# Two quantized convolutions on 8 cores: how maxima over partitions are taken, and when the second weights are prepared

## What was changed

The reduction over partitions on GpSimd (`partition_all_reduce`) is replaced, at all four places, by this: VectorE multiplies the 128 x 128 identity by the column of partial maxima, TensorE multiplies the result by a matrix of ones, so that each partition gets all 128 values in a row, and VectorE takes the maximum of that row. The identity is a new input; it is read at the start, and again at the end of the first convolution, because its place in SBUF is used in between. The second weights and the core's own slice of them are read at the start on ScalarE's DMA queue and quantized right after the first weights. Their slice lies in the last ring slot, and not any more in the slot of the first image, so that this slot is reloaded in turn. Warm-up products of TensorE: two behind each of seven counts of `range_found` near the end of x in place of fifteen behind the last but one piece.

```diff
-W2_STEPS, W2_SCALED, W2_ROUNDED, UNITS = 2, 5, 6, 8
-WARM = 15
+UNITS = 4
+WARM, WARM_FROM = 2, B - TAILS + TAILS * TAIL - 7
...
-        w_own = ring[:, slot_b(0), 0:9 * OC].rearrange("p (t o) -> p t o", t=9)
+        w_own = early[:, 16 * P:16 * P + 9 * OC].rearrange("p (t o) -> p t o", t=9)
...
         def _(sp):
                 elif j == SLOTS - 1:
-                    sp.wait_ge(w_ready, 1)
+                    sp.wait_ge(w_ready, 1 + BH)
...
-            sp.dma_start(w2_raw, w2.rearrange("p t o -> p (t o)")).then_inc(w_loaded[1], 16)
...
-                if p == 1:
-                    sp.wait_ge(stored[slot_b(0)], 16)
-                    sp.wait_ge(aggregated, 1)
-                    sp.dma_start(w_own, w2_own).then_inc(w_loaded[2], 16)
-                elif p > 1:
+                if p > 0:
                     next_x(p - 1)
-                if p == W2_ROUNDED + BH + 1:
-                    sp.wait_ge(w_ready, 1 + BH)
-                    next_x(0)
             next_x(B - SLOTS - 1)
+            sp.wait_ge(shared_done, B * CH)
+            sp.dma_start(ident, diagonal).then_inc(ident_loaded, 16)
...
         def _(pool):
-            pool.wait_ge(part_max, 1)
-            nc.gpsimd.partition_all_reduce(w_range[:, 0:1], w_part[:, 0:1], P, RMAX).then_inc(all_max, 1)
-            pool.wait_ge(part_max, 2)
-            nc.gpsimd.partition_all_reduce(v("x_range"), v("x_part"), P, RMAX).then_inc(all_max, 1)
+            nc.gpsimd.memset(ones, 1.0).then_inc(ones_ready, 1)
...
-                if (p, c) == (W2_STEPS - 1, 0):
-                    pool.wait_ge(part_max, 3)
-                    nc.gpsimd.partition_all_reduce(w_range[:, 1:2], w_part[:, 1:2], P, RMAX).then_inc(all_max, 1)
-            pool.wait_ge(part_max, 4)
-            nc.gpsimd.partition_all_reduce(v("z_range"), v("z_part"), P, RMAX).then_inc(all_max, 1)
+            pool.wait_ge(shared_done, B * CH)
+            nc.gpsimd.memset(ones, 1.0).then_inc(ones_ready, 1)
...
         def _(pe):
+            def fold(k):
+                pe.wait_ge(spots_ready, k + 1)
+                pe.matmul(psum[:, SPARE, 0:P], ones, spots, start=True, stop=True).then_inc(folded, 1)
+
+            pe.wait_ge(ones_ready, 1)
+            fold(0)
+            fold(1)
             pe.wait_ge(w_ready, 1)
             pe.wait_ge(cleared, 1)
-            pe.wait_ge(range_found, B - TAILS + TAILS * TAIL - 1)
-            for _ in range(WARM):
-                pe.matmul(psum[:, SPARE, 0:CN], w1_t[:, 0, :], w1_t[:].rearrange("p k o -> p (k o)")[:, 0:CN],
-                          start=True, stop=True)
+            for piece in range(WARM_FROM, B - TAILS + TAILS * TAIL):
+                pe.wait_ge(range_found, piece)
+                for _ in range(WARM):
+                    pe.matmul(psum[:, SPARE, 0:CN], w1_t[:, 0, :], w1_t[:].rearrange("p k o -> p (k o)")[:, 0:CN],
+                              start=True, stop=True)
+            fold(2)
...
         def _(act):
             act.dma_start(pars[:], par).then_inc(par_loaded[0], 16)
+            act.dma_start(ident, diagonal).then_inc(ident_loaded, 16)
             act.dma_start(sign_rows, gamma1_rows).then_inc(par_loaded[1], 16)
+            act.dma_start(w2_raw, w2.rearrange("p t o -> p (t o)")).then_inc(w_loaded[1], 16)
+            act.dma_start(w_own, w2_own).then_inc(w_loaded[2], 16)
...
-                    elif g == 1:
-                        act.wait_ge(part_max, 3)
...
         def _(dve):
+            def max_of_all(k, whole, part):
+                dve.wait_ge(ident_loaded, 16 * (1 + k // 3))
+                nc.vector.tensor_scalar(spots, ident, part, None, ALU.mult).then_inc(spots_ready, 1)
+                dve.wait_ge(folded, k + 1)
+                link(nc.vector.tensor_reduce(whole, psum[:, SPARE, 0:P], AX.X, ALU.max))
...
             nc.vector.tensor_copy(products[:, SHARED_ROW * P:], taps[:, 1]).then_inc(w_ready, 1)
+            w_range_of(1, w2_raw)
+            w_rate_of(1)
+            dve.wait_ge(w_scaled, 2)
+            dve.wait_ge(cleared, 2)
+            for k in range(BH):
+                round_w2(k)
             for a in range(EARLY, B - TAILS):
                 find_range(a)
...
-            nc.vector.tensor_reduce(v("x_part"), x_max, AX.X, ALU.max).then_inc(part_max, 1)
-            dve.wait_ge(all_max, 2)
+            link(nc.vector.tensor_reduce(v("x_part"), x_max, AX.X, ALU.max))
+            max_of_all(2, v("x_range"), v("x_part"))
...
-            w_range_of(1, w2_raw)
...
-            nc.vector.tensor_scalar(v("z_part"), v("above"), v("scale1"), pars[:, 1:2],
-                                    ALU.mult, ALU.add).then_inc(part_max, 1)
-            link(shift_of(0, pars[:, 1:2]))
-            dve.wait_ge(all_max, 4)
+            link_later(shift_of(0, pars[:, 1:2]))
+            link(nc.vector.tensor_scalar(v("z_part"), v("above"), v("scale1"), pars[:, 1:2], ALU.mult, ALU.add))
+            max_of_all(3, v("z_range"), v("z_part"))
```

More of the change, by code:

```diff
@@ L12 @@
 F16 = mybir.dt.float16
-RMAX = bass.bass_isa.ReduceOp.max
 CORES = 8
@@ L133, in build_program @@
     same_channel = given("same_channel", (P, P + 3 * POS))
+    diagonal = given("diagonal", (P, P))
     out = nc.dram_tensor("out", (P, B * N2), F32, kind="ExternalOutput").ap()
@@ L182, in build_program @@
         stats2 = u_room[:, P + 6 * POS:P + 6 * POS + 6 * B].rearrange("p (b s) -> p b s", s=6)
+        fold_room = u_room[:, P + 6 * POS + 6 * B:4 * P + 6 * POS + 6 * B]
+        ident, ones, spots = (fold_room[:, k * P:(k + 1) * P] for k in range(3))
         triples = sb("triples", [P, B, 3], F32)
@@ L217, in build_program @@
         range_found = sem("range_found")
-        part_max = sem("part_max")
-        all_max = sem("all_max")
+        ident_loaded = sem("ident_loaded")
+        ones_ready = sem("ones_ready")
+        spots_ready = sem("spots_ready")
+        folded = sem("folded")
         w_rate = sem("w_rate")
@@ L463, in _ @@
                     mm.then_inc(own_done, 1)
-            pe.wait_ge(w_ready, 1 + BH)
             pe.wait_ge(combined, B * CH)
+            pe.wait_ge(ones_ready, 2)
+            fold(3)
             for r in range(B):
@@ L493, in _ @@
             nc.scalar.activation(w_raw, w_raw, ACT.Identity, bias=v("magic"), scale=w_steps[:, 0:1]).then_inc(w_scaled, 1)
+            act.wait_ge(w_loaded[2], 16)
+            act.wait_ge(w_rate, 2)
+            nc.scalar.activation(w_own, w_own, ACT.Identity, bias=v("magic"),
+                                 scale=w_steps[:, 1:2]).then_inc(w_scaled, 1)
             def scale(p, rows):
@@ L582, in _ @@
             link(nc.vector.memset(triples[:], 1.0))
+            def max_of_all(k, whole, part):
[3 more added lines that the diff above has]
+                link(nc.vector.tensor_reduce(whole, psum[:, SPARE, 0:P], AX.X, ALU.max))
             def w_range_of(n, weights):
                 dve.wait_ge(w_loaded[n], 16)
-                nc.vector.tensor_reduce(w_part[:, n:n + 1], weights, AX.X, ALU.max,
-                                        apply_absolute_value=True).then_inc(part_max, 1)
+                link(nc.vector.tensor_reduce(w_part[:, n:n + 1], weights, AX.X, ALU.max, apply_absolute_value=True))
+                max_of_all(n, w_range[:, n:n + 1], w_part[:, n:n + 1])
             def w_steps_of(n):
@@ L603, in _, with w_rate_of, round_w2 @@
             link(nc.vector.tensor_scalar(sign_rows, sign_rows, 2.0, -1.0, ALU.mult, ALU.add))
[L604 to L608, removed]
+            def w_rate_of(n):
+                add_tiny, invert, times_levels = w_steps_of(n)
+                link(add_tiny())
+                link(invert())
+                times_levels()
+            w_rate_of(0)
+            def round_w2(k):
+                nc.vector.tensor_scalar(w2_t[:, :, k:k + 3, k, :], w_own.rearrange("p (y x) o -> p y x o", y=3),
+                                        MAGIC, None, ALU.subtract).then_inc(w_ready, 1)
             def find_range(a):
@@ L658, in unit_steps @@
                         lambda: nc.vector.tensor_tensor(v("unit_gamma"), v("unit"), gamma, ALU.mult))
[L660 to L666, removed]
             def add_rows(p, h, lo, hi):
@@ L755, in _ @@
                     add_half(p + 1, c // 2)
[L757 to L766, removed]
+                if c == 0 and UNITS <= p < UNITS + 4:
                     dve.wait_ge(step, links[0])
@@ L863 @@
                         "gamma1_rows": gamma1_rows, "par": np.ascontiguousarray(par),
-                        "x_own": np.ascontiguousarray(x_own), "same_channel": same_channel})
+                        "x_own": np.ascontiguousarray(x_own), "same_channel": same_channel,
+                        "diagonal": np.eye(P, dtype=np.float32)})
     nc = bacc.Bacc("TRN2", target_bir_lowering=False, num_devices=CORES)
```

## The computation

```python
def quant(x):                        # one step for the whole tensor
    s = max(abs(x)) + 1e-12
    return round(x / s * 127) / 127 * s

def qconv(x, w): return conv3x3(quant(x), quant(w), padding=1)

out = qconv(x, w1)
out = relu(bn(out, gamma1, beta1))   # batch statistics per channel
out = qconv(out, w2)
out = bn(out, gamma2, beta2)
return relu(out + x)
```

## Baseline

| | |
|---|---|
| time, median of 3 runs | 627.23 us (lowest 627.01) |
| the profiled execution: its own time / span of its slowest core | 630.98 / 629.2 us |
| TensorE, VectorE, ScalarE, GpSimd busy | 63%, 84%, 63%, 44% of the span |
| chain that ended last: TensorE / DMA / VectorE / issue | 48% / 27% / 13% / 5% |
| DMA rate in most slices of the load of x | 337 to 343 GB/s |
| range search of one whole image on VectorE | 3416 ns |
| load of x and its maximum, then first convolution, then the rest | to about 163, 495 and 629 us |

### Its profile

One profiled execution on the slowest core, in us unless ns is written; L12 is line 12 of the kernel. 1 busy time (PEld: TensorE's weight loads), 2 busy tenths in 40 slices (PEclk: granted clock), 3 DMA queues, 4 the chain that ended last, 5 costly groups with the idle time before them and its releaser, 6 DMA issues.

```text
span 629.2 us, 11177 instructions; the slowest of 8 cores (622.8 to 629.2 us)
## 1 busy us (share of the span) xinstructions
PE 396.5 (63%) x4471; PEld 314.5 (50%) x4471; DVE 530.9 (84%) x871; ACT 394.2 (63%) x299; POOL 274.0 (44%) x305
## 2 busy tenths in 40 slices
PE   0000000000492999999989999999999478898620
PEld 0000000000272888888778888888888345555410
DVE  1599866778672899999899999999999999999576
ACT  0000000000372899999799999999996299998636
POOL 2000000000142898989799898998988200000000
PEclk9999999999886999999999999999999779999965
DMA  8999999999120399999999998000000189999989
GB/s 252 331 337 339 340 338 339 343 343 328 58 103 0 146 244 308 337 318 330 325 323 315 326 319 299 7 3 2 1 3 1 61 301 330 340 340 337 334 291 339
DMA packets 17908, 153.05 MB, mean 243 GB/s; under 512 B 2112, under 2 KB 3008, under 8 KB 6848
## 3 DMA queue, kind: packets, MB, share of 16 engines
q1 hardware_dynamic: 17424, 151.68, 72.3%
q10 hardware_dynamic: 432, 0.66, 0.4%
HBM read 117.00 MB, written 35.32 MB: 242 GB/s over the span
## 4 chain that ended last, share of the span: by engine, by line
PE 48%; DMA 27%; DVE 13%; issue 5%; ACT 4%; POOL 2%; SPq 0%; ACTq 0%; another core or an unknown queue 0%; POOLq 0%; DVEq 0%
PE psum L455 19%; DMA ring<-x 18%; PE psum L408 15%; DMA ring<-y_spill 5%; DVE q L811 5%; PE psum L405 4%; PE psum L406 4%; PE psum L437 3%; DMA ring<-gamma_rows 3%; ACT ring L562 2%; DVE ring L612 2%; ACT ring L554 2%; PE psum L443 1%; DVE ring L789 1%; DVE u L793 1%
## 5 line engine op out<-in xcount | busy, mean ns | idle before, releaser
L500 ACT ACTIVATE ring<-ring,numbers 128x1680 f32<-128x1680 f32 (+1 forms) x64 | 107.8, 1687 | 141.2 <-DVE numbers L650 138.2
L455 PE MATMUL psum<-q,w_t 128*128 128x196 f16 x1432 | 148.0, 251 | 13.1 <-DVE tops L701 13.1
L373 POOL TENSOR_TENSOR ring<-ring 128x392 f32<-128x392 f32 x128 | 134.4, 1050 | 47.2 <-ACT ring L527 39.9
L701 DVE CUSTOM_DVE_ANT_0 ring<-psum,ring 128x784 f32<-128x784 f32 x128 | 122.7, 958 | 32.8 <-POOL ring L373 17.9
L455 PEld LDWEIGHTS psum<-q,w_t 128*128 128x128 f16 x1432 | 126.6, 97 | 14.2 <-DVE tops L701 13.8
L708 DVE BATCH_NORM_STATS2 ring<-ring 128x6 f32<-128x392 f32 x256 | 131.2, 552 | 0.0
L612 DVE TENSOR_REDUCE ring<-ring 128x1 f32<-128x3136 f32 x29 | 98.3, 3416 | 23.2 <-DMA ring<-x 23.2
L527 ACT COPY ring<-psum 128x588 f32<-128x588 f32 (+1 forms) x128 | 91.0, 711 | 38.9 <-PE psum L437 15.5
L510 ACT ACTIVATE q<-ring,numbers 128x1456 f16<-128x1456 f32 (+1 forms) x61 | 107.4, 1760 | 0.0
L398 PE MATMUL psum<-w_t 128*128 128x392 f16 x15 | 4.7, 500 | 161.7 <-DVE ring L643 161.7
L475 PE MATMUL psum<-q,w_t 128*32 128x392 f16 x1536 | 80.5, 357 | 28.0 <-DVE q L811 24.2
(11 more groups left out here) (94 smaller groups left out, 465.5 us busy)
## 6 DMA issues: line engine op xcount, KB each, us to landing
ring<-x SPq DMA_DIRECT2D x47, 1568.0 KB, 33.5
y_spill<-ring SPq DMA_DIRECT2D x18, 1568.0 KB, 16.2
ring<-y_spill SPq DMA_DIRECT2D x18, 1568.0 KB, 21.7
out<-ring SPq DMA_DIRECT2D x14, 392.0 KB, 3.9
ring<-x SPq DMA_DIRECT2D x12, 392.0 KB, 24.5
ring<-x_own SPq DMA_DIRECT2D x3, 1568.0 KB, 38.4
ring<-x_own SPq DMA_DIRECT2D x1, 980.0 KB, 34.2
w_t<-x_own SPq DMA_DIRECT2D x1, 588.0 KB, 9.1
```

Of the source, the lines that this page charges most:

```text
L373: op = nc.gpsimd.tensor_tensor(here[:, 0:2], here[:, 2:4], here[:, 4:5].broadcast_to([P, 2, CN2]), ALU.add)
L455: mm = pe.matmul(bank, w1_t[:, ODD_ROW * row + 5 * k + weight, :], rows(c, row + 2 * k)[:, :, AT_COL[at_col]:AT_COL[at_col] + W2], start=( ...
L500: nc.scalar.activation(here, here, ACT.Identity, bias=v("magic"), scale=v("x_steps")).then_inc(scaled, 1)
L701: nc.vector.tensor_tensor_reduce(y1_chunk(g), own_psum[:, g % 2], shared[:, g % 2, 0:4], 1.0, LOWEST, ALU.add, ALU.max, tops[:, g:g + 1]). ...
```

## Timing with the edit

The edit saved 2.3% of the run time.

The changed kernel takes 613.42 us (median of 4 runs) against 627.33 us before (median of 4): ratio 0.9766, 95% interval 0.9733 to 0.9798. The medians differ by 13.9 us, and by the ratio the changed kernel is 2.3% faster. On a second chip the same two kernels gave 613.61 and 630.43 us, 16.8 us apart, ratio 0.9731 (0.9678 to 0.9783). A ratio is taken from runs in the fast state alone, while a median may also hold a slow one, so the two differ a little.

A forecast was written before the change was run, and what follows sets the result against it. The prediction took GpSimd to bound the kernel where the change acts. Its sum was 627.2 - 11.3 - 4 - 2.5 + 2.2 + 1 + 1 = 613.6 us; with a smoother ramp it forecast 612.0, between 606 and 618.

The forecast's parts named there:

- The stop in the early chunk: Early chunk of the first convolution: GpSimd's idle gaps around a maximum over partitions go; about 11.3 us gained.
- The stop behind the maximum of x: Start of the first convolution: GpSimd's 7.36 us of idleness after the maximum of x goes; about 4 us gained.
- The wait for the image that is read again: Stall of 3.03 us on a reloaded image goes, its ring slot being reloaded about eight images earlier; 2.5 us counted.
- The added load: Load of x: second weights, their slice and the diagonal add 0.73 MB at 340 GB/s; 2.2 us lost.
- The folds: Maxima of x and z: scaling, product and reduction, 1.0 us, replace 0.47 us each; 1 us lost for both together.
- The lower clock at the start: First chunks: the spread warm-up may leave TensorE at its lower clock; 1 us held against the change.
- a smoother ramp of TensorE: Outside the sum: a smoother ramp without a second idle stretch of TensorE may bring 1 to 2 us more.
- the plain sum: The forecast's terms added to 627.2 us, without the smoother ramp: 613.6 us.
- The strongest way to slower: GpSimd gaps belong to its ordinary instructions and stay; only added load and folds remain, 630.4 us; chance of slower 0.03.

## Review

### Why the prediction was right

The main cause of the 13.9 us is one reduction over partitions on GpSimd early in the first convolution, that of the second weights' maximum. With that single instruction of the kernel before exchanged for a plain copy, and nothing else, the kernel took 615.63 us against 628.98 on the same chip, 13.4 us less, ratio 0.9791 (0.9767 to 0.9815); the copy leaves this maximum unreduced, so it shows a cause and is no kernel to use. The reduction itself lasts 0.38 us; GpSimd stood still 7.23 us ahead of it and 7.07 us behind it, with no releaser in the profile. The prediction named this stop, its cause and its engine, and forecast 612.0 us in a range of 606 to 618; the time is 613.42.

The Trainium skill, GPSIMD Engine Reference, section Instruction dispatch, says that the first call of a freshly loaded GpSimd kernel pays a code load of about 6 us that shows as no instruction. The stop of 7.23 us ahead of the reduction agrees in kind and is somewhat longer; the way back, which the page does not price, cost 7.07 us. What GpSimd does in these stretches no row shows.

Term by term, in the order of the sum; sizes of stages are means over the eight cores of a profiled execution, and a chunk is a quarter of an image, of which the first convolution has 128:

- The stop in the early chunk, put at 11.3 us: 13.5 measured. From TensorE's first use of a GpSimd sum to the 16th combined chunk the kernel before takes 55.80 us, and 42.34 with the copy. The term took TensorE's wait and left out what follows it. After its idleness TensorE ran from 202.3 to 207.0 us at a granted clock of 0.50 to 0.52 (1.2 GHz) and did 25 products where the kernel with the copy did 47: about 2 us (on the slowest core).
- The stop behind the maximum of x, put at 4 us: from ScalarE's first scaling to TensorE's first use of a GpSimd sum it is 2.78 us, before 6.88, so 4.1 us, as forecast. But the reading, that the change from the reduction of x to the sums costs it, was incomplete. With a copy in place of the reduction of x as well, the stop stayed at 7.52 us; only with a small sum put behind the reduction of the first weights, in the load, did it go, and from ScalarE's first scaling to the eighth combined chunk the kernel then took 23.57 us in place of 29.40. Any reduction in front of the first sum leaves the way back unpaid until that sum; the change works because it takes all of them away.
- The wait for the image that is read again, put at 2.5 us: gone in the profile after, and worth about 1 us. From the 40th to the 64th combined chunk it is 56.91 us, before 58.00. With the first ring slot's reload put back to its old, late place in the changed kernel the wait was 0 to 3.28 us by core, the stage 57.82 us, and the time 615.06 us. The term was too large: it took the slowest core's wait, and in the kernel before the wait is 0 to 3.03 us by core.
- The added load, put at 2.2 us: the range of x was complete at 162.1 us before, and in two profiled executions after at 162.7 and 163.4 us, so about 1 us. That is not resolved: three forms of the kernel before, all without the added load, stood at 161.6, 161.9 and 164.2 us, and why it may be less than the bytes at 340 GB/s give was not tried.
- The folds, that is the two maxima of x and behind the first convolution taken through TensorE, put at 0.5 us more each: 1.06 us at the maximum of x (2.37 against 1.31 us) and 1.11 us at the second maximum (from the scale's last step to the first scaling 3.25 us, before 2.14). The product in float32 alone takes 0.80 us, as two instructions, and the scaling and the reduction 0.29 us each.
- The lower clock at the start, put at 1 us of loss, and the remark that a smoother ramp of TensorE may bring 1 to 2 us more: together they came to 0.3 us of gain. From TensorE's first use of a GpSimd sum to the eighth combined chunk the changed kernel takes 22.02 us, the kernel before with the copy in the early chunk 22.33. TensorE's first products took 0.49 us and reached 0.33 us about 3 us later, at a granted clock of 1.00 throughout, so that a lower clock is the reason is not shown. With the fifteen warm-up products in one block instead, VectorE waited 4.15 us for the fold behind them (0.89 us in the changed kernel) and the kernel took 616.15 us, so the spread form is the better one with a fold on TensorE.
- The remark brought the forecast from 613.6 to 612.0 us; the plain sum was nearer.

Together these terms make 15.8 us. The mean span of the eight cores fell by 16.9 and 15.7 us in the two profiled executions of the changed kernel, and the medians, which go by the slowest core, by 13.9 and 16.8 us on the two chips. The errors were of both signs: 2.2 us too little for the early stop, 1.2 us too little for the folds, and 1 to 1.5 us too much each for the reload, the load and the clock. That the plain sum lies 0.2 us from the measured time is therefore in part luck; the mechanism of the main term is not. The strongest way to slower, that the stops belong to ordinary sums and stay, is refuted by the copy in the early chunk and by the small sum.

The folds on TensorE are thus not what earns most. The changed kernel with all four maxima on GpSimd, the second weights still quantized in the load, took 616.06 us, 2.1% faster than before. Two copies and a small sum on GpSimd in the kernel before, with no fold and no added load, took 613.88 us, as much as the changed kernel (613.42 and 613.61), though the ratio of 0.9688 is lower, because the kernel before took 633.15 us on that chip; that form leaves two maxima unreduced and is no kernel to use. Whether a kernel that keeps its maxima on GpSimd with such a small sum beats the folds was not tried.

### What to carry to other kernels

A custom instruction of 0.38 us on GpSimd between ordinary sums took 14.7 us of GpSimd here, and the profile shows it as "issue" idleness on both sides of it; look there before its duration. Put it where GpSimd is idle, and put a small sum behind it there too, or take it to another engine if its result is needed right before the next sums. The Trainium skill, GPSIMD Engine Reference, section When to use GPSIMD, lists reductions over partitions as something only GpSimd can do; here an identity scaled by the column, a product with ones and a row maximum did it on VectorE and TensorE in 1.06 us more than GpSimd's reduction and with no stop.

### What the hardware showed that was not expected

- A plain copy on GpSimd runs with no stop in either condition: between sums, where it took 0.54 us, and behind a reduction, where it took 0.19 us. Its length does not tell the condition, for behind the small sum it took 0.19 us too. The sum after the copy behind the reduction still paid 7.52 us, and it started 155 us after the reduction. So the way back is charged neither by time nor at the next instruction, but at the next sum.
- The same way back lasted 6.6 to 7.75 us with the load over, over all cores of the kernel before, and 9.5 to 11.6 us over all cores when a small sum asked for it during the load, while x was being read. The reason was not looked for.
- Eleven idle microseconds cost TensorE about 2 more: its granted clock was 0.50 to 0.52 for the 4.7 us behind them, and it did 25 products there where the kernel with the copy did 47.
